# Weaving a shared expert's late steps into the tile loop of a mixture of experts

## The chip, the cores and the metric

The kernel runs on one core of a Trainium2 chip. Its metric is the device time of one execution in microseconds (us), as the median of several runs. A profiled execution gives the trace: each instruction's start and length on TensorE (PE, with its weight loads as PEld), VectorE (DVE), ScalarE (ACT) and GpSimd (POOL), the DMA transfers, and TensorE's granted clock. SP is the engine that only issues DMAs and waits.

## The reference

The model is one "macaron" block on x of shape 4 x 512 x 256 (4 batches of 512 tokens, 2048 tokens in all): half a feed-forward layer, attention, half a feed-forward layer, each behind a layer norm and added to x. The feed-forward layer has a shared expert and 16 routed experts, of which each token takes two:

```python
router_logits = flat @ router_w.T
probs = jax.nn.softmax(router_logits, axis=-1)
topk_w, topk_idx = jax.lax.top_k(probs, TOP_K)        # TOP_K = 2, 16 experts
topk_w = topk_w / jnp.sum(topk_w, axis=-1, keepdims=True)
shared = jax.nn.silu(flat @ shared_gate_w) * (flat @ shared_up_w) @ shared_down_w   # 256 -> 256 -> 256
...
h = jax.nn.silu(g) * u                                 # per expert, 256 -> 128
dn = jax.lax.ragged_dot(h, down_w, group_sizes)        # 128 -> 256
routed = jnp.zeros_like(flat).at[sorted_tok].add(sorted_w[:, None] * dn)
...
x = x + 0.5 * ffn(layernorm(x))
x = x + attention(layernorm(x))
x = x + 0.5 * ffn(layernorm(x))
```

All of it is in float32. The change touches only the second feed-forward layer, which ends the kernel.

## The kernel before, in words

The kernel is raw: each engine has its own program, written out in order, and the programs meet only in semaphores. An engine that waits holds up everything behind the wait in its program; nothing reorders the work.

Float32 products are made of three matmuls (`product`, lines 1543 to 1549): each operand is held as a high half and a low half, and high by high, high by low and low by high are added up in a bank. So every operand first needs a high half, written by ScalarE as a rounded copy, and a low half, written by VectorE as the difference.

The second feed-forward layer goes through these stages, with f = 1 in the functions:

- Tokens are routed, and their normalized rows scattered to a table in DRAM that is sorted by expert (`to_experts`). The table is read back as 48 tiles of 128 rows, in 24 pairs. The tiles are sorted so that those that hold rows of the first three batches come first.
- The tile loop (`tiles`, one version on each of PE, ACT and DVE). In iteration p TensorE does four things in order: it transposes the rows of pair p+1 (line 1647), multiplies pair p by its experts' gate and up weights (line 1661), transposes the hidden tile of pair p-1 (line 1670), and multiplies pair p-2 by the down weights (line 1683). ScalarE writes the high half of x of pair p+1 (line 775), the silu of pair p (782), the high half of h of pair p-1 (787), and evicts the result of pair p-2 (793, counted by the semaphore `r_ev`). VectorE writes the low half of x of pair p+1 (1217), the product of silu and up (1226), and the low half of h of pair p-1 (1234). SP stores each evicted pair to DRAM (399).
- The gathers (`fetch`, line 527): GpSimd issues one indirect DMA for each of the 4 batches x 2 choices x 4 blocks of 128 tokens, 32 in all, in program order, each of 128 rows of 1 KB. `stored` waits until the pairs that a batch needs are in DRAM; how many that are is computed on the chip and read from memory. The gathers also wait for counts of evicted pairs, which spread them out in time. Gathers of one batch land in a place in SBUF that some earlier step has left.
- Combining (`combine_block`, line 1247): VectorE multiplies each gathered block by its weight and adds it to x; two blocks make half an output DMA of SP (line 506).
- The shared expert (`gate_up`, `shared`, `shared_mul`, `shared_hi`, `shared_lo`, `down`, `shared_add`) has 4 steps, one for each batch, with two pieces of gate and up in each (pieces 0 to 7, one for each 128 hidden columns). Steps 0 and 1 run ahead of the tile loop. Steps 2 and 3 run behind it: pieces 4 and 5, then 6, the down of step 2, piece 7, the down of step 3. In between VectorE combines batches 1, 2 and 3; the shared adds of step 3 are the last thing that it does.

PSUM has eight banks. In the tile loop the transposes of x alternate between banks 0 and 1, gate and up between 2 and 3, the transposes of h between 4 and 5, and the results between 6 and 7. The late shared steps use the same banks when the loop is over.

Of the kernel before, what the change touches and what calls it, by code (L numbers as in the profile page):

```python
# [5 lines left out]
P = 128  # L6
# [15 lines left out]
KT = D // P  # L22
# [58 lines left out]

SLOW_FROM = 9

# [64 lines left out]
def build(nc, t):  # L148
    with ExitStack() as ctx:  # L149
# [67 lines left out]
        m.yx = R[:, O_Z:O_Z + TOPK * QB * D].bitcast(F32).rearrange("p (k t d) -> p k t d", k=TOPK, t=QB)  # L217
# [24 lines left out]
        m.rk_sb = c.cut(QB * NE)  # L242
        m.raw = Rw[:, 0:2 * 4 * PART].rearrange("p (c b n) -> p c b n", c=2, b=4)
# [64 lines left out]

def shared_place(m, f, k):
    if k < 2 * EARLY[f]:  # L310
        return m.sg_first[:, k % 2].rearrange("p (i d) -> p i d", i=2)
    return m.sg_later[:, k % 2]

LANDING = {(0, 0): 0, (0, 2): 2, (0, 3): 3, (1, 0): 0, (1, 1): 1}


def landing(m, f, b, k, i):

    if (f, b) in LANDING:
        q, half = LANDING[f, b], i % 2
        at = q * S + half * D
        return m.xT[:, k, i // 2, at:at + D].bitcast(F32)
    if (f, b) == (1, B - 1):
        return m.yx[:, k, i, :]
    return m.yb[:, 0, k, i, :]
# [37 lines left out]
def sync_program(nc, sp, t, m, s):  # L365
# [133 lines left out]
    for b in range(B):  # L499
        out_v = t["out"][b * S:(b + 1) * S, :].rearrange("(p t) d -> p t d", p=P)  # L500
        for h in range(2):
            sp.wait_ge(s["comb1"], 2 * b + h + 1)
            if b == B - 1:
                sp.wait_ge(s["x_add"], 4 * QB - 1 + h)
# [7 lines left out]
def pool_program(nc, pool, m, s):  # L512
# [197 lines left out]
    for j in range(TOPK * QB):  # L710
        pool.wait_ge(s["r_ev"], NPAIR + SLOW_FROM + 12 + j // 2)
# [11 lines left out]
def act_program(nc, act, t, m, s):  # L723
# [35 lines left out]
    def shared(f, k):  # L759
        act.wait_ge(s["gu"], 2 * QB * f + k + 1)  # L760
        wait(act, s["h_lo"], 2 * QB * f + k - 1)
        nc.scalar.activation(shared_place(m, f, k), halves(bank[4 + k % 2][:]), ACT.Silu).then_inc(s["silu"], 1)

    def shared_hi(f, k):
        act.wait_ge(s["h"], 2 * QB * f + k + 1)
        wait(act, s["dn"], 2 * QB * f + 2 * (k // 2))
        nc.scalar.activation(halves(m.hT[:, k % 2, 0, :]), shared_place(m, f, k), ACT.Copy).then_inc(s["h_hi"], 1)

    def tiles(f):
        for p in range(-1, NPAIR + 2):  # L770
            if p + 1 < NPAIR:
# [3 lines left out]
                nc.scalar.activation(m.xsT[:, b, 0].rearrange("p j n -> p (j n)"), bank[b][:], ACT.Copy)\  # L775
                    .then_inc(s["r_xhi"], 1)
            if 0 <= p < NPAIR:
# [4 lines left out]
                nc.scalar.activation(m.hr[:, b], gate, ACT.Silu).then_inc(s["r_silu"], 1)  # L782
            if 0 <= p - 1 < NPAIR:
# [3 lines left out]
                nc.scalar.activation(m.hrT[:, b, 0, :], bank[4 + b][:, 0:2 * P], ACT.Copy)\  # L787
                    .then_inc(s["r_hhi"], 1)
            if 0 <= p - 2:
# [3 lines left out]
                nc.scalar.activation(m.dnb[:, b], bank[6 + p % 2][:], ACT.Copy).then_inc(s["r_ev"], 1)  # L793

# [178 lines left out]
    for k in range(2 * EARLY[1], 2 * QB):  # L973
        shared(1, k)
        shared_hi(1, k)
# [3 lines left out]
def dve_program(nc, dve, m, s):  # L979
# [214 lines left out]
    def shared_mul(f, k):  # L1194
        dve.wait_ge(s["silu"], 2 * QB * f + k + 1)
        sg = shared_place(m, f, k)
        v_.tensor_tensor(sg, halves(bank[shared_banks(f, k // 2)[0] + k % 2][:]), sg, ALU.mult).then_inc(s["h"], 1)

    def shared_lo(f, k):
        j, sg = k % 2, shared_place(m, f, k)  # L1200
        dve.wait_ge(s["h_hi"], 2 * QB * f + k + 1)
        v_.tensor_tensor(halves(m.hT[:, j, 1, :]), sg, halves(m.hT[:, j, 0, :].bitcast(F32)), ALU.subtract)\  # L1202
            .then_inc(s["h_lo"], 1)

    def shared_add(f, step):
        for i in range(2):
            dve.wait_ge(s["dn"], 2 * QB * f + 2 * step + i + 1)
            x2 = X[:, QB * step + 2 * i:QB * step + 2 * i + 2, :].rearrange("p t d -> p (t d)")
            v_.scalar_tensor_tensor(out=x2, in0=bank[shared_banks(f, step)[1] + i][:], scalar=0.5, in1=x2, op0=ALU.mult, op1=ALU.add)\  # L1209
                .then_inc(s["x_add"], 1)  # L1210

    def tiles(f):
        for p in range(-1, NPAIR + 1):
            if p + 1 < NPAIR:
                b = (p + 1) % 2
                dve.wait_ge(s["r_xhi"], NPAIR * f + p + 2)
                v_.tensor_tensor(m.xsT[:, b, 1].rearrange("p j n -> p (j n)"), bank[b][:],
# [4 lines left out]
            if 0 <= p < NPAIR:  # L1222
# [3 lines left out]
                v_.tensor_tensor(m.hr[:, b], up, m.hr[:, b], ALU.mult).then_inc(s["r_h"], 1)  # L1226
            if p in range(B * TOPK):
# [3 lines left out]
            if 0 <= p - 1:  # L1231
                b = (p - 1) % 2
                dve.wait_ge(s["r_hhi"], NPAIR * f + p)
                v_.tensor_tensor(m.hrT[:, b, 1, :], bank[4 + b][:, 0:2 * P], m.hrT[:, b, 0, :].bitcast(F32),
                                 ALU.subtract).then_inc(s["r_hlo"], 1)
            for j in COMBINE_AT.get(p, ()):
                combine_block(f, 0, j // QB, j % QB)

    def combine_block(f, b, k, i):

        if i == 0:
            dve.wait_ge((m.y_first, m.y_in)[k][b], 16 * QB * (f + 1))
            if k == 0 and (f, b) != (1, B - 1):
                dve.wait_ge(s["x_add"], 2 * QB * f + 2 * (b + 1))
# [292 lines left out]
    st.settle()  # L1537
    shared_add(1, 3)
# [13 lines left out]
def pe_program(nc, pe, m, s):  # L1552
# [74 lines left out]

    def tile_words(f):
# [5 lines left out]
    def tiles(f, word):  # L1634
# [3 lines left out]
        for p in range(-1, NPAIR + 2):  # L1638
            if p + 1 < NPAIR:
                b = (p + 1) % 2  # L1640
                wait(pe, s["r_xlo"], NPAIR * f + p)
                pe.wait_ge(m.xs_in[(p + 1) % (NT // 2)], XS_F * f + 32 * ((p + 1) // (NT // 2) + 1))
                for j in range(2):
                    i = 2 * (p + 1) + j
                    for kt in range(KT):
                        at = (j * KT + kt) * P
                        last = nc.tensor.transpose(bank[b][:, at:at + P], m.rows[:, i % NT, kt * P:(kt + 1) * P], ident)
# [17 lines left out]
            if 0 <= p - 1 < NPAIR:  # L1665
                b = (p - 1) % 2
                pe.wait_ge(s["r_h"], NPAIR * f + p)
                wait(pe, s["r_hlo"], NPAIR * f + p - 2)
                for j in range(2):
                    last = nc.tensor.transpose(bank[4 + b][:, j * P:(j + 1) * P], m.hr[:, b, j, :], ident)  # L1670
                last.then_inc(s["r_ht"], 1)
            if 0 <= p - 2:
# [13 lines left out]
                last.then_inc(s["r_dn"], 1)  # L1686
# [328 lines left out]
```

## Time and profile before

| | us |
|---|---|
| median of 3 runs | 1169.43 (1169.2 to 1169.79) |
| the profiled execution, its own time | 1169.36 |
| its span, first to last instruction | 1167.2 |
| TensorE busy | 1085.8 (93%) |
| VectorE busy | 875.7 (75%) |
| ScalarE busy | 726.9 (62%) |
| GpSimd busy | 341.5 (29%) |

TensorE's mean granted clock is 0.979 of full speed. The span is what the trace shows; the rest of the time lies around it. Busy shares are means over stages that have different limits: for a change at the end of the kernel, the stretch from about 1114 us (pair 16 of the second layer's tile loop) to the end is to be read by itself, engine by engine. Matmuls are pipelined, so that the start of the next one says more than a length.

### The profile page before, as it was taken

To read this page: it belongs to the slowest core of one execution; us is meant where nothing else is said; L and a number is where in the kernel's file an instruction comes from. 1 tells how busy PE (TensorE), PEld (TensorE's weight loads), DVE (VectorE), ACT (ScalarE), POOL (GpSimd) and SP (SyncE) were. 2 spreads that over 40 slices of the span, in tenths; PEclk is the share of its full clock that TensorE was granted. 3 is DMA by queue.
4 is the path that set the end of the run, shared out by engine and by line. 5 is a ranking of instruction groups with operands and counts; after the bars stand their busy time and mean duration, and the time that the engine had idled before them with its cause. 6 is when DMAs were issued, how large, how long until landed. Compare 5 with 4: busy or idle time off the path is not lost. (4 is left out here: it accounts for less than half of the span.)

```text
span 1167.2 us, 20308 instructions
## 1 busy us (share of the span) xinstructions
PE 1085.8 (93%) x6338; PEld 943.9 (81%) x6338; DVE 875.7 (75%) x1935; ACT 726.9 (62%) x1485; POOL 341.5 (29%) x402
## 2 busy tenths in 40 slices
PE   5659989999999999999999999999999999987996
PEld 4559977787878878888888888888888888776995
DVE  7866569877777787777778787777778778767766
ACT  4626536766666766677667666766776666643662
POOL 2731288400013553400154340014200104432044
PEclk9779999999999999999999999999999999998999
DMA  9958533100028914830273470002000003274755
GB/s 307 320 190 252 160 115 113 33 1 1 1 72 289 338 50 156 302 111 1 95 260 120 149 271 1 1 19 83 1 1 1 1 1 128 79 266 161 216 182 172
DMA packets 64503, 146.46 MB, mean 125 GB/s; under 512 B 7312, under 2 KB 48912, under 8 KB 63120
## 3 DMA queue, kind: packets, MB, share of 16 engines
q1 hardware_dynamic: 57808, 121.04, 31.1%
q0 software_dynamic: 6288, 18.88, 4.8%
q10 hardware_dynamic: 304, 5.24, 1.3%
q8 instruction: 55, 0.90, 0.3%
q14 instruction: 48, 0.39, 0.1%
HBM read 107.39 MB, written 78.91 MB: 160 GB/s over the span
## 5 line engine op out<-in xcount | busy, mean ns | idle before, releaser
L1546 PE MATMUL bank<-R 128*128 128x512 f32 (+2 forms) x1056 | 401.2, 380 | 23.2 <-DVE R L1202 10.4
L1548 PE MATMUL bank<-R 128*128 128x512 f32 (+2 forms) x1056 | 380.2, 360 | 0.0
L1547 PE MATMUL bank<-R 128*128 128x512 f32 (+2 forms) x1056 | 379.5, 359 | 0.0
L1546 PEld LDWEIGHTS bank<-R 128*128 128x128 f32 x1056 | 204.8, 194 | 53.3 <-DVE R L1202 12.1
L1548 PEld LDWEIGHTS bank<-R 128*128 128x128 f32 x1056 | 204.2, 193 | 29.0
L1547 PEld LDWEIGHTS bank<-R 128*128 128x128 f32 x1056 | 205.3, 194 | 23.0
L1368 DVE TENSOR_REDUCE soft<-bank 128x1 f32<-128x512 f32 x256 | 174.9, 690 | 65.0 <-PE bank L1548 63.1
L869 ACT ACTIVATE work<-bank,soft 128x512 f32<-128x512 f32 x256 | 175.4, 687 | 56.0 <-DVE soft L1368 55.6
L1361 DVE SCALAR_TENSOR_TENSOR R<-bank,bias,R 128x512 fp32r<-128x512 f32 x192 | 143.2, 748 | 67.3 <-ACT R L863 65.8
L880 ACT ACTIVATE R<-bank 128x512 fp32r<-128x512 f32 x256 | 139.1, 597 | 67.6 <-PE bank L1774 67.4
L1381 DVE TENSOR_TENSOR R<-bank,R 128x512 fp32r<-128x512 f32 x256 | 167.6, 678 | 3.2 <-ACT R L880 1.0
L1774 PE MATMUL bank<-cst,work 128*128 128x128 f32 x1024 | 133.9, 273 | 13.5 <-issue 11.7
L863 ACT ACTIVATE R<-bank,bias 128x512 fp32r<-128x512 f32 x128 | 88.1, 689 | 83.3 <-PE bank L1548 83.3
L1774 PEld LDWEIGHTS bank<-cst,work 128*128 128x128 f32 x1024 | 114.9, 140 | 30.0 <-issue 22.3
L1782 PE MATMUL bank<-R 128*128 128x512 f32 x256 | 100.4, 392 | 0.0
L1784 PE MATMUL bank<-R 128*128 128x512 f32 x256 | 99.8, 390 | 0.0
L1783 PE MATMUL bank<-R 128*128 128x512 f32 x256 | 99.6, 389 | 0.0
L586 POOL CAST R<-work 128x256 fp32r<-128x256 f32 x64 | 26.2, 410 | 246.2 <-PE bank L1548 139.3
L874 ACT ACTIVATE work<-work,soft 128x512 f32<-128x512 f32 x128 | 87.7, 720 | 1.6 <-DVE soft L1373 1.6
L519 POOL DMA_INDIRECT xs_dram<-work,pos x64 | 69.2, 1081 | 61.5 <-DVE pos L1084 42.2
L527 POOL DMA_INDIRECT R<-y_tiles,gpos x48 | 47.2, 983 | 110.7 <-ACT work L793 58.6
L1377 DVE TENSOR_SCALAR work<-work,soft 128x512 f32<-128x512 f32 x128 | 75.9, 593 | 4.5
(158 smaller groups left out, 1571.8 us busy)
## 6 DMA issues: line engine op xcount, KB each, us to landing
xs_dram<-in_empty SPq DMA_DIRECT2D x16, 2176.0 KB, 13.1
work<-in_parts SPq DMA_DIRECT2D x64, 256.0 KB, 4.1
work<-in_ffn_w SPq DMA_DIRECT2D x34, 384.0 KB, 4.6
work<-xs_dram SPq DMA_DIRECT2D x96, 128.0 KB, 2.6
y_tiles<-work SPq DMA_DIRECT2D x48, 256.0 KB, 2.8
w_dram<-work SPq DMA_DIRECT2D x16, 768.0 KB, 4.0
R<-w_dram SPq DMA_DIRECT2D x16, 768.0 KB, 6.7
y_tiles<-in_empty ACTq DMA_DIRECT2D x2, 2176.0 KB, 13.9
```

The costliest lines, as they stand in the source:

```text
L869: nc.scalar.activation(m.Pm[:, qb, :], bank[2 + qb % 2][:], ACT.Exp, bias=m.mx[:, qb:qb + 1], scale=1.0, accum_out=m.sm[:, qb:qb + 1]).the ...
L880: nc.scalar.activation(m.PT[:, 0, kb, :], bank[4 + kb % 2][:], ACT.Copy).then_inc(s["t_hi"], 1)
L1361: v_.scalar_tensor_tensor(out=dst[:, 1, :], in0=bank[bk][:], scalar=m.bias[:, which, h:h + 1], in1=dst[:, 0, :].bitcast(F32), op0=ALU.add, ...
L1368: v_.reduce_max(m.mx[:, qb:qb + 1], bank[2 + qb % 2][:], AX_X, negate=True).then_inc(s["max"], 1)
L1381: v_.tensor_tensor(m.PT[:, 1, kb, :], bank[4 + kb % 2][:], m.PT[:, 0, kb, :].bitcast(F32), ALU.subtract)\
L1546: nc.tensor.matmul(out, ah, bh, start=(i == 0 and first), stop=False)
L1547: nc.tensor.matmul(out, ah, bl, start=False, stop=False)
L1548: last = nc.tensor.matmul(out, al, bh, start=False, stop=(i == n - 1))
L1774: ins = nc.tensor.transpose(bank[4 + kb % 2][:, qb * P:(qb + 1) * P], m.Pm[:, qb, kb * P:(kb + 1) * P], ident)
L1782: nc.tensor.matmul(bank[1][:], vh, ph, start=(kb == 0), stop=False)
L1783: nc.tensor.matmul(bank[1][:], vh, pl, start=False, stop=False)
L1784: ins = nc.tensor.matmul(bank[1][:], vl, ph, start=False, stop=(kb == QB - 1))
```

## The change

The late shared steps leave their place behind the tile loop and are put into its iterations 16 to 23, at the end of each program's iteration: a piece of gate and up (12 matmuls, `woven`) behind iterations 16, 17, 20 and 21, and half a down (12 matmuls, `woven_down`) behind 18, 19, 22 and 23. From pair 16 on the transposes of x use bank 0 alone and those of h bank 4 alone (`tile_banks`), each with one more wait for the bank; banks 1 and 5 go to the woven pieces. ScalarE's and VectorE's shares of a piece are put into the same and the next iteration: the silu and the product behind the piece's iteration, the high and low halves behind the silu and the product of the next pair.

The storage moves with it. The shared hidden values lie in a staging area (`sg_woven`) in place of the last rows' buffers; their high and low halves in batch 1's part of the transposed x (`woven_half`). So batch 1's gathers now land in batch 2's part of it, and wait for 6 pieces in place of 4; batch 3's land in batch 3's part, and wait for all 8 pieces at once, in place of the loop's last down product and a piece at a time. The counts that gathers of batches 1 and 2 wait for change from `j // 2` to `j // 3`, and batch 2's from 12 to 11. VectorE combines batch 0 in two runs of four blocks in iterations 21 and 22 (before, in three runs in 21 to 23), batch 1 in iterations 23 and 24, and batches 2 and 3 behind the loop; the shared adds come in the iterations of the half downs, so that all of them are done before a batch is combined.

```diff
+COMBINE_TWO = {21: (0, 0), 22: (0, 1), 23: (1, 0), 24: (1, 1)}
+WOVEN = {16: 4, 17: 5, 20: 6, 21: 7}
+WOVEN_DOWN = {18: (2, 0), 19: (2, 1), 22: (3, 0), 23: (3, 1)}
+WEAVE = 16
...
+def tile_banks(f, p):
+    return (0, 4) if f == 1 and p >= WEAVE else (p % 2, 4 + p % 2)
...
-LANDING = {(0, 0): 0, (0, 2): 2, (0, 3): 3, (1, 0): 0, (1, 1): 1}
+LANDING = {(0, 0): 0, (0, 2): 2, (0, 3): 3, (1, 0): 0, (1, 1): 2, (1, 3): 3}
...
     stored(1, 1)
-    pool.wait_ge(s["gu"], 2 * QB + 4)
+    pool.wait_ge(s["gu"], 2 * QB + 6)
     for j in range(TOPK * QB):
-        pool.wait_ge(s["r_ev"], NPAIR + SLOW_FROM + 8 + j // 2)
+        pool.wait_ge(s["r_ev"], NPAIR + SLOW_FROM + 8 + j // 3)
         fetch(1, 1, j)
     stored(1, 2)
     pool.wait_ge(s["r_xt"], NPAIR + MOST)
     for j in range(TOPK * QB):
-        pool.wait_ge(s["r_ev"], NPAIR + SLOW_FROM + 12 + j // 2)
+        pool.wait_ge(s["r_ev"], NPAIR + SLOW_FROM + 11 + j // 3)
         fetch(1, 2, j)
     stored(1, 3)
-    pool.wait_ge(s["r_dn"], 2 * NPAIR)
+    pool.wait_ge(s["gu"], 4 * QB)
     for j in range(TOPK * QB):
-        pool.wait_ge(s["gu"], 3 * QB + 1 + j // 2)
         fetch(1, 3, j)
...
+            if f == 1 and p - 1 in WOVEN:                 # ScalarE, behind the silu of pair p
+                shared_hi(1, WOVEN[p - 1])
...
+            if f == 1 and p in WOVEN:                     # ScalarE, end of iteration p
+                shared(1, WOVEN[p])
...
-    for k in range(2 * EARLY[1], 2 * QB):
-        shared(1, k)
-        shared_hi(1, k)
...
+            if f == 1 and p - 1 in WOVEN:                 # VectorE, behind the product of pair p
+                shared_lo(1, WOVEN[p - 1])
...
+            if f == 1 and p in WOVEN:                     # VectorE, end of iteration p
+                shared_mul(1, WOVEN[p])
+            if f == 1 and p in WOVEN_DOWN:
+                step, i = WOVEN_DOWN[p]
+                shared_add_half(1, step, i, (1, 5)[i])
+            if f == 0:
+                for j in COMBINE_AT.get(p, ()):
+                    combine_block(0, 0, j // QB, j % QB)
+            elif p in COMBINE_TWO:
+                combine_half(1, *COMBINE_TWO[p])
...
-    shared_h(1, 4)
-    combine_half(1, 1, 0)
-    shared_h(1, 5)
-    combine_half(1, 1, 1)
-    shared_h(1, 6)
-    shared_add(1, 2)
-    combine_half(1, 2, 0)
-    shared_h(1, 7)
-    combine_half(1, 2, 1)
-    combine_half(1, 3, 0)
-    combine_half(1, 3, 1)
-    dve.wait_ge(s["comb1"], 2 * B)
-    st.settle()
-    shared_add(1, 3)
+    for b in (2, 3):
+        combine_half(1, b, 0)
+        combine_half(1, b, 1)
...
+    def woven(k):
+        j, tok = k % 2, slice(k // 2 * S, (k // 2 + 1) * S)
+        if k == 2 * EARLY[1]:
+            pe.wait_ge(s["r_xlo"], NPAIR + WEAVE)
+            pe.wait_ge(s["r_hlo"], NPAIR + WEAVE)
+        pe.wait_ge(s["h"], 2 * QB + k)
+        pe.wait_ge(s["x_add"], 2 * QB + 2 * (k // 2))
+        for g, out in ((0, bank[5]), (1, bank[1])):
+            last = product(nc, out[:], [(Wg[0][:, kt, g, j * P:(j + 1) * P], Wg[1][:, kt, g, j * P:(j + 1) * P],
+                                         xT[:, 0, kt, tok], xT[:, 1, kt, tok]) for kt in range(KT)])
+        last.then_inc(s["gu"], 1)
+
+    def woven_down(step, i):
+        pe.wait_ge(s["h_lo"], 2 * QB + step * 2 + 2)
+        for qb in (2 * i, 2 * i + 1):
+            tok = slice(qb * P, (qb + 1) * P)
+            last = product(nc, bank[(1, 5)[i]][:, (qb % 2) * D:(qb % 2 + 1) * D],
+                           [(woven_half(m, k, 0)[:, tok], woven_half(m, k, 1)[:, tok], Wd[0][:, k, :], Wd[1][:, k, :])
+                            for k in range(2)])
+        last.then_inc(s["dn"], 1)
...
-                wait(pe, s["r_xlo"], NPAIR * f + p)
+                wait(pe, s["r_xlo"], NPAIR * f + p + (f == 1 and p + 1 > WEAVE))
...
-                wait(pe, s["r_hlo"], NPAIR * f + p - 2)
+                wait(pe, s["r_hlo"], NPAIR * f + p - 2 + (f == 1 and p - 1 > WEAVE))
...
+            if f == 1 and p in WOVEN:                     # TensorE, end of iteration p
+                woven(WOVEN[p])
+            if f == 1 and p in WOVEN_DOWN:
+                woven_down(*WOVEN_DOWN[p])
...
-    gate_up(1, 4)
-    gate_up(1, 5)
-    pe.wait_ge(s["r_ev"], 2 * NPAIR)
-    gate_up(1, 6)
-    down(1, 2)
-    gate_up(1, 7)
-    down(1, 3)
```

## Rows read from the trace of the kernel before

**Rows 1.** Table of stretches: busy us (instructions) per engine, clock, DMA share, GB/s.
```profile
1114.63:1139.12 24.49, 24.34 (x204) 23.73 (x203) 14.79 (x34) 14.94 (x34) 12.32 (x14) 1.00 0.55 165
1139.12:1164.64 25.52, 18.71 (x98) 15.81 (x96) 17.46 (x36) 5.40 (x9) 13.72 (x14) 0.93 0.53 169
```
**Rows 2.** VectorE in order of time, the end: start, length, line, operation, count.
```profile
1163.33 1.29 DVE L1209 SCALAR_TENSOR_TENSOR X<-bank,X 128x512 f32<-128x512 f32 x2
```
**Rows 3.** TensorE in order of time, iteration 21 of the tile loop.
```profile
1128.63 0.60 PE L1647 MATMUL bank<-cst,work 128*128 128x128 f32 x4
1128.99 0.36 PE L1546 MATMUL bank<-R 128*128 x1
...
1130.49 0.38 PE L1670 MATMUL bank<-cst,work 128*128 128x128 f32 x2
...
1131.43 0.60 PE L1647 MATMUL bank<-cst,work 128*128 128x128 f32 x4
```
**Rows 4.** ScalarE in order of time, iteration 21, then a late shared piece.
```profile
1130.69 0.38 ACT L782 ACTIVATE work<-bank 128x256 f32<-128x256 f32 x1 [0.78 <-PE bank L1548]
1130.97 0.38 ACT L787 ACTIVATE R<-bank 128x256 fp32r<-128x256 f32 x1
1131.63 0.60 ACT L793 ACTIVATE work<-bank 128x512 f32<-128x512 f32 x1 [0.28 <-PE bank L1548]
...
1142.07 0.60 ACT L762 ACTIVATE work<-bank 128x512 f32<-128x512 f32 x1 [2.15 <-PE bank L1548]
1143.42 0.63 ACT L767 ACTIVATE R<-work 128x512 fp32r<-128x512 f32 x1 [0.76 <-DVE work L1197]
```
**Rows 5.** VectorE in order of time, iteration 21, then a late shared piece.
```profile
1129.95 0.69 DVE L1217 TENSOR_TENSOR R<-bank,R 128x512 fp32r<-128x512 f32 x1 [0.89 <-ACT R L775]
1131.11 0.42 DVE L1226 TENSOR_TENSOR work<-bank,work 128x256 f32<-128x256 f32 x1 [0.47 <-ACT work L782]
1131.45 0.41 DVE L1234 TENSOR_TENSOR R<-bank,R 128x256 fp32r<-128x256 f32 x1
...
1144.09 0.73 DVE L1202 TENSOR_TENSOR R<-work,R 128x512 fp32r<-128x512 f32 x1 [0.70 <-ACT R L767]
1144.74 1.66 DVE L1247 SCALAR_TENSOR_TENSOR X<-R,wt,X 128x256 f32<-128x256 f32 x4
```
**Rows 6.** GpSimd in order of time, gathers of batches 1, 2 and 3.
```profile
1132.50 0.97 POOL L527 DMA_INDIRECT R<-y_tiles,gpos  x1 [0.61 <-ACT work L793]
1133.78 0.95 POOL L527 DMA_INDIRECT R<-y_tiles,gpos  x1 [0.30 <-issue]
1136.59 0.95 POOL L527 DMA_INDIRECT work<-y_tiles,gpos  x1 [1.87 <-DMA y_tiles<-work]
...
1145.35 1.08 POOL L527 DMA_INDIRECT work<-y_tiles,gpos  x1 [0.30 <-issue]
1146.73 0.95 POOL L527 DMA_INDIRECT R<-y_tiles,gpos  x1 [0.30 <-issue]
...
1155.94 0.95 POOL L527 DMA_INDIRECT R<-y_tiles,gpos  x1 [0.30 <-issue]
```
**Rows 7.** What reads or writes `y_tiles`, 1136 to 1167 us: landing times.
```profile
DMA to landing us min/median/max: 2.7/3.3/4.6
```
**Rows 8.** TensorE in order of time, the late shared steps behind the loop.
```profile
1139.12 0.40 PE L1546 MATMUL bank<-R 128*128 128x512 f32 x1
...
1141.87 0.39 PE L1546 MATMUL bank<-R 128*128 128x512 f32 x1
...
1149.98 0.28 PE L1546 MATMUL bank<-R 128*128 128x256 f32 x1
...
1151.42 0.40 PE L1546 MATMUL bank<-R 128*128 128x512 f32 x1
...
1158.05 0.39 PE L1546 MATMUL bank<-R 128*128 128x256 f32 x1 [3.72 <-DVE R L1202]
```
**Rows 9.** Table of stretches, the end.
```profile
1160.00:1162.00 2.00, 2.00 (x11) 2.00 (x11) 1.54 (x4) 0.00 (x0) 0.00 (x0) 0.50 0.52 195
```

More of the change, by code:

```diff
@@ L761, in shared @@
         wait(act, s["h_lo"], 2 * QB * f + k - 1)
-        nc.scalar.activation(shared_place(m, f, k), halves(bank[4 + k % 2][:]), ACT.Silu).then_inc(s["silu"], 1)
+        gate = bank[4 + k % 2]
+        if f == 1 and k >= 2 * EARLY[1]:
+            gate = bank[5]
+        nc.scalar.activation(shared_place(m, f, k), halves(gate[:]), ACT.Silu).then_inc(s["silu"], 1)
     def shared_hi(f, k):
@@ L766, in shared_hi @@
         wait(act, s["dn"], 2 * QB * f + 2 * (k // 2))
-        nc.scalar.activation(halves(m.hT[:, k % 2, 0, :]), shared_place(m, f, k), ACT.Copy).then_inc(s["h_hi"], 1)
+        hi = woven_half(m, k, 0) if f == 1 and k >= 2 * EARLY[1] else m.hT[:, k % 2, 0, :]
+        nc.scalar.activation(halves(hi), shared_place(m, f, k), ACT.Copy).then_inc(s["h_hi"], 1)
     def tiles(f):
@@ L1196, in shared_mul @@
         sg = shared_place(m, f, k)
-        v_.tensor_tensor(sg, halves(bank[shared_banks(f, k // 2)[0] + k % 2][:]), sg, ALU.mult).then_inc(s["h"], 1)
+        up = bank[1] if f == 1 and k >= 2 * EARLY[1] else bank[shared_banks(f, k // 2)[0] + k % 2]
+        v_.tensor_tensor(sg, halves(up[:]), sg, ALU.mult).then_inc(s["h"], 1)
     def shared_lo(f, k):
@@ L1201, in shared_lo, with shared_add_half @@
         dve.wait_ge(s["h_hi"], 2 * QB * f + k + 1)
-        v_.tensor_tensor(halves(m.hT[:, j, 1, :]), sg, halves(m.hT[:, j, 0, :].bitcast(F32)), ALU.subtract)\
-            .then_inc(s["h_lo"], 1)
+        hi, lo = (woven_half(m, k, l) if f == 1 and k >= 2 * EARLY[1] else m.hT[:, j, l, :] for l in range(2))
+        v_.tensor_tensor(halves(lo), sg, halves(hi.bitcast(F32)), ALU.subtract).then_inc(s["h_lo"], 1)
+    def shared_add_half(f, step, i, bk):
+        dve.wait_ge(s["dn"], 2 * QB * f + 2 * step + i + 1)
+        x2 = X[:, QB * step + 2 * i:QB * step + 2 * i + 2, :].rearrange("p t d -> p (t d)")
+        v_.scalar_tensor_tensor(out=x2, in0=bank[bk][:], scalar=0.5, in1=x2, op0=ALU.mult, op1=ALU.add)\
+            .then_inc(s["x_add"], 1)
     def shared_add(f, step):
         for i in range(2):
[L1207 to L1210, printed above, removed]
+            shared_add_half(f, step, i, shared_banks(f, step)[1] + i)
     def tiles(f):
@@ L1233, in tiles @@
                 dve.wait_ge(s["r_hhi"], NPAIR * f + p)
[L1234 to L1237, printed above, removed]
+                v_.tensor_tensor(m.hrT[:, b, 1, :], bank[tile_banks(f, p - 1)[1]][:, 0:2 * P],
+                                 m.hrT[:, b, 0, :].bitcast(F32), ALU.subtract).then_inc(s["r_hlo"], 1)
+            if f == 1 and p in WOVEN:
[8 more added lines that the diff above has]
+                combine_half(1, *COMBINE_TWO[p])
     def combine_block(f, b, k, i):
@@ L1242, in combine_block @@
             dve.wait_ge((m.y_first, m.y_in)[k][b], 16 * QB * (f + 1))
-            if k == 0 and (f, b) != (1, B - 1):
-                dve.wait_ge(s["x_add"], 2 * QB * f + 2 * (b + 1))
+            if k == 0 and f == 0:
+                dve.wait_ge(s["x_add"], 2 * (b + 1))
+            elif k == 0:
+                dve.wait_ge(s["x_add"], 2 * QB + 2 * (b + 1))
             st.settle()
@@ L1646, in tiles @@
                         at = (j * KT + kt) * P
-                        last = nc.tensor.transpose(bank[b][:, at:at + P], m.rows[:, i % NT, kt * P:(kt + 1) * P], ident)
+                        last = nc.tensor.transpose(bank[bk][:, at:at + P], m.rows[:, i % NT, kt * P:(kt + 1) * P], ident)
                 last.then_inc(s["r_xt"], 1)
```

22 lines of the change are left out of this document (12 added, 10 removed).

## The prediction

> **What bounds the kernel now.** I read the table of stretches first, then the chain of waits, then each engine in order of time from pair 16 of the second FFN on (the change touches nothing earlier). In the table the reader is to see two regimes [rows 1]: in the last ten iterations of the tile loop TensorE is busy 24.34 of 24.49 us; in the late shared steps behind them 18.71 of 25.52. The chain of waits names only VectorE at the end; its last operations are the two adds of the last shared step, over at 1164.6 [rows 2]; the final output DMA takes the span from there to 1167.2, 2.6 us. The profiled run's own time is 1169.36, so 2.16 us lie around the span; the median of the runs is 1169.43, 0.07 more.
>
> One pair of tiles costs TensorE 2.80 us. With the iteration of the rows (p = 21, from 1128.63) as zero: transposes at 0, gate and up products at 0.36, transposes of the hidden tile at 1.86 and behind them the down product of pair p-2, next iteration at 2.80 [rows 3]. ScalarE starts the pair's silu at 2.06, its next operation at 2.34, and the eviction of pair p-2 at 3.00, done at 3.60 [rows 4]. VectorE runs the low half of x at 1.32, the multiply at 2.48 and the low half of h at 2.82, done at 3.23 [rows 5].
>
> GpSimd is the engine to watch. A gather that had waited for an eviction (done at 1132.23) starts 0.27 later, at 1132.50 [rows 4, 6]; its successor follows after 1.28; the first gather of the next batch comes 2.81 after that one [rows 6]; and from 1136.59 to 1155.94 sixteen gathers run with nothing to hold them, 15 intervals of 1.29. So GpSimd issues the last 16 gathers in 20 us, under TensorE's shared steps. From issue to landing they take 2.7, 3.3 and 4.6 us (least, median, most) [rows 7].
>
> **What the change does to TensorE.** It moves the shared steps' four gate-and-up pieces behind pairs 16, 17, 20 and 21 and four half downs behind 18, 19, 22 and 23; instruction counts stay. A piece of gate and up is 12 matmuls, 1139.12 to 1141.87, 2.75 us; a half down is 12, 1149.98 to 1151.42, 1.44 us [rows 8]. TensorE has no gap in the pairs, so each piece pushes all later evictions by its full length.
>
> The new waits, in order. The first piece needs bank 5, so it waits for the low half of h of pair 15, 0.43 us into the next iteration's place: with a semaphore's 0.06, a stall of 0.49. The half down behind pair 18 waits for the low half of the piece before it: ScalarE's high half queues behind the silu (2.34 + 0.63, the 0.63 from [rows 4]), VectorE needs 0.69 more [rows 5], ready at 3.76 against 2.80: a stall of 0.96. Behind pair 22 the same wait is longer, because VectorE first runs the multiply of the last piece (its silu starts some 0.2 behind the piece and takes 0.60 [rows 4], so the multiply is at 0.83; operations of this size follow each other by 0.65 [rows 5]) and then, moved here, four combining operations of 0.40 each [rows 5]; then come x's low half (0.65), the tile multiply (0.34) and the shared low half (0.69 and 0.06), ready at 4.82: a stall of 2.02.
>
> At nothing I cost the single banks: x's low half is done at 2.01 where the next transposes come at 2.80 or later (behind a woven multiply it starts at 1.43, still in time); h's low half is done 0.43 into the next iteration, whose hidden transposes come at 1.86 [rows 3]. If that cover fails, a pair grows by the lateness. The other moved pieces wait for results one iteration old. At nothing too SP's queue: the outputs stand behind the store of pair 23, which now comes near 1161, but the last output is due ten microseconds later.
>
> Starts of iterations: 16 at 1114.63; 17 at 1114.63 + 2.80 + 0.49 + 2.75 = 1120.67; 18 at 1126.22; 19 at 1126.22 + 2.80 + 0.96 + 1.44 = 1131.42; 20 at 1135.66; 21 at 1141.21; 22 at 1146.76; 23 at 1146.76 + 2.80 + 2.02 + 1.44 = 1153.02. In 23 the down of pair 21 ends 2.44 later (1.50 for the gate and up products, 0.94 for the rest; no transposes of x stand ahead [rows 3]), at 1155.46; eviction from 0.20 later for 0.60: 1156.26.
>
> **What this does to GpSimd.** The gathers are in program order, and the two last of batch 2 (j = 6, 7) wait for 9 + 11 + 6 // 3 = 22 evicted pairs, pair 21 the last: the first starts at 1156.53. Behind it stand the other one and all eight of batch 3. From the reference's inputs I counted the tiles that each batch needs: batches 0 to 3 need 9, 16, 17 and 20 pairs, so no data of pair 21 is wanted; the wait is by count, and the stores aren't late. Batch 3's own waits (16 gate-and-up pieces, at 1146.8, and pair 19's store) have passed by then. Then: 1156.53 + 1.28 + 2.81 + 7 x 1.29 = 1169.65 for the last gather, where it was 1155.94 [rows 6].
>
> The 2.81 is the largest judgment: it is 1.5 more than an interval and contains reading the counts for the next batch; in the one place where a gather has just waited for an eviction and the batch changes, as here, it shows. In the free-running stretch the same change of batch (1145.35 to 1146.73) cost an ordinary 1.38 [rows 6]. I take 2.81 and keep 1.28 as the other end.
>
> **The end.** Landing 3.3 [rows 7]: 1172.95. Four combining operations in a row take 1.66 [rows 5], with 0.06 to start: 1174.67. VectorE is through with the pairs near 1159.5 and with batches 1 and 2 (twelve operations of 0.40) near 1164.5, so nothing else is late; the two adds at the end are gone (1.3 us [rows 2]), but they stood ahead of a landing that now comes later. Output 2.6: 1177.27. Outside the span 2.16: **1179.4**, 0.85% over the median.
>
> The DMA: Bandwidth & Descriptors page of the Trainium skill, "Anatomy of one DMA", puts a GpSimd DMA at about 2.0 us plus its bytes over 436 GB/s. For a gather of 128 rows of 1 KB that is an estimate of 2.3 us, by which the sum would be 1178.4; no gather of the tail landed in under 2.7, so the sum stays with the rows.
>
> Bounds. Below: no stalls (3.47 less), the change of batch hidden (1.53 less), the quickest landing (0.6 less): 1173.8. Above: landing of 4.6 (1.3 more), and a slow clock. After TensorE stood still 3.72 us [rows 8] its granted clock was 0.50 at 1160 to 1162 [rows 9], the level of 1.2 GHz. If the stall of 2.02 did that, the 3.9 us between it and the eviction would at most double: together 1184.6.
>
> **Rivals.**
> First, the stalls are absent, since ScalarE and VectorE are idle 40% of the pairs' stretch [rows 1] and may run ahead: 1173.8 to 1176.5. Against it: the waits are a chain through two engines that begins only when the pair's silu is out.
>
> Second, the clock falls at the stalls: 1182 or more. For it, the fall [rows 9]; against it, the standstill before that was nearly twice as long, and in the pairs' stretch the clock was 1.00 throughout [rows 1].
>
> Third, faster. TensorE's 6.8 idle us of the tail are filled, and the gathers don't set the end. Then the last gather goes out no later than at 1155.94, and the time is 1155.94 + 3.3 + 1.72 + 2.6 + 2.16 = 1165.7, 3.7 us less. The Trainium skill's Trace Analysis page, "Optimization Strategy", speaks for this: where the busiest engine changes between regimes, interleaving the regimes may help. The trace does show two such regimes. What decides is the last gather's issue: with 13.4 us to run from the eviction of pair 21, the kernel gains only if that gather goes out before 1159.5, so if the eviction ends before about 1146, ten us earlier than I have it. TensorE's pieces alone (15.3 us) forbid that.
>
> Fourth, no change: TensorE hides half of the woven work (7.6 us) in slack that its modelled ends conceal, and the change of batch is hidden too (1.5): about 1170.3. Against it: no idle time in the pairs [rows 1] from which to take it.
>
> **How the numbers follow.** My forecast with its own range (1176.5 to 1182) gets 0.64; no stalls 0.14; slow clock 0.08; faster 0.06; no change 0.08. The range 1173.5 to 1183.5 holds the first two and most of the third and leaves out under 2 in 10. About 0.2% (2.3 us) is what can be told from no change: slower 0.86, same 0.08, faster 0.06.
>
> **What would show it.** In the changed trace: iterations 16 and 17 near 5.5 to 6.1 us long; TensorE waiting about 1 us for a shared low half behind pair 18 and 2 behind pair 22; the eviction of pair 21 over near 1156; ten gathers behind it, the first of batch 3 with a longer gap ahead of it, the last near 1169.6; VectorE idle before its last four operations, waiting for a landing. A last gather before 1160 makes the forecast wrong whatever the rest; so does an end set by VectorE's queue rather than by a landing.

## The result and the profile after

The changed kernel takes 1181.9 us (median, 1180.14 to 1184.52) where the kernel before took 1169.81 us (1169.2 to 1171.39) on the same chip: a ratio of 1.0104, interval 1.0091 to 1.0117. It is slower by 12.1 us; the forecast was 1179.4, slower by 10. The profiled execution took 1182.02 us, with a span of 1179.9.

The stretches of the changed kernel, as in [rows 1] (span of time, its length, busy us of PE, PEld, DVE, ACT and POOL with instructions, granted clock, DMA share, GB/s):

```profile
1114.63:1150.00 35.37, 34.20 (x245) 31.67 (x244) 16.13 (x31) 16.05 (x35) 12.61 (x14) 1.00 0.36 112
1150.00:1160.00 10.00, 7.61 (x63) 7.20 (x61) 7.67 (x19) 3.90 (x9) 6.28 (x7) 1.00 0.43 132
1160.00:1162.00 2.00, 0.74 (x4) 0.75 (x5) 2.00 (x6) 0.00 (x0) 1.39 (x3) 0.89 0.62 184
1162.00:1179.90 17.90, 0.67 (x4) 0.37 (x2) 7.29 (x18) 0.60 (x1) 7.63 (x7) 0.50 0.58 196
```

TensorE's work did move: it is through soon after 1162, and up to 1160 the granted clock was 1.00, the level of 2.4 GHz. The last 17.9 us hold 0.67 us of its work; before the change it was busy for 18.71 of the 25.52 us behind its tile loop [rows 1]. So the weaving emptied TensorE's tail, and the kernel got slower.

The instructions of TensorE that begin iteration 16 (first line) and those that it idled for (the bracket: idle us, and what ended it):

```profile
1115.91 0.60 PE L1696 MATMUL bank<-cst,work 128*128 128x128 f32 x4
1119.24 0.47 PE L1571 MATMUL bank<-R 128*128 128x512 f32 x1 [0.38 <-issue]
1131.34 0.39 PE L1571 MATMUL bank<-R 128*128 128x256 f32 x1 [0.79 <-DVE R L1224]
1152.91 0.39 PE L1571 MATMUL bank<-R 128*128 128x256 f32 x1 [1.74 <-DVE R L1224]
1161.26 0.38 PE L1571 MATMUL bank<-R 128*128 x1 [1.91 <-DVE R L1260]
```

Iteration 16 starts 1.28 us later than in the execution of [rows 1] (1114.63), ahead of everything that the change touches; two runs below take that up. The next three waits are the three that the forecast named. The last one (the down product of pair 23, behind combining on VectorE) it did not name.

GpSimd's gathers (L542) from the sixth of batch 2 on; those into `work` are batch 2's, those into `R` batch 3's. They answer to [rows 6]:

```profile
1155.23 0.95 POOL L542 DMA_INDIRECT work<-y_tiles,gpos  x1 [0.30 <-issue]
1157.89 0.94 POOL L542 DMA_INDIRECT work<-y_tiles,gpos  x1 [1.71 <-ACT work L814]
1159.13 0.95 POOL L542 DMA_INDIRECT work<-y_tiles,gpos  x1 [0.30 <-issue]
1160.39 1.21 POOL L542 DMA_INDIRECT R<-y_tiles,gpos  x1 [0.30 <-issue]
1161.90 1.22 POOL L542 DMA_INDIRECT R<-y_tiles,gpos  x1 [0.30 <-issue]
1163.43 1.67 POOL L542 DMA_INDIRECT R<-y_tiles,gpos  x1 [0.30 <-issue]
1165.40 1.07 POOL L542 DMA_INDIRECT R<-y_tiles,gpos  x1 [0.30 <-issue]
...
1170.52 0.94 POOL L542 DMA_INDIRECT R<-y_tiles,gpos  x1 [0.30 <-issue]
```

The seventh gather of batch 2 (1157.89) waits 1.71 us for an eviction, that of pair 21, over at 1157.62. Nine gathers stand behind it; the last goes out at 1170.52, where it was 1155.94 [rows 6]. Then VectorE, in place of [rows 2]:

```profile
1162.62 3.43 DVE L1283 SCALAR_TENSOR_TENSOR X<-work,wt,X 128x256 f32<-128x256 f32 x8
1170.95 1.67 DVE L1283 SCALAR_TENSOR_TENSOR X<-R,wt,X 128x256 f32<-128x256 f32 x4 [4.89 <-DMA R<-y_tiles,gpos]
1173.35 1.67 DVE L1283 SCALAR_TENSOR_TENSOR X<-R,wt,X 128x256 f32<-128x256 f32 x4 [0.73 <-DMA R<-y_tiles,gpos]
```

VectorE stands idle for 4.89 and 0.73 us, both times until a gather has landed: the gathers set the end, no longer VectorE's queue. Behind the last combine SP waits twice (SP's own waits in the stretch 1150 to the end: for whom, us, times, longest):

```profile
SPq L521 <- DVE X L1283: 7.8, 3, 6.4
SPq L156 <- PEq L156: 2.6, 1, 2.6
SPq L156 <- DMA out_x<-X: 1.7, 1, 1.7
```

First for the output to land, then 2.6 us more in the end-of-program wait (L156), for TensorE's queue. In the kernel before, that last wait was 0.2 us, so it holds 2.4 us of the difference between the two profiles, and nothing of it was forecast; the same view of the kernel before:

```profile
SPq L149 <- DMA out_x<-X: 1.8, 1, 1.8
SPq L149 <- PEq L149: 0.2, 1, 0.2
```

### The profile page after: what moved, and what is told of

It is laid out like the page before. It is cut to its first block, busy times and chain, and to the rows that moved or that the text cites. A ratio compares the mean times of both kernels' runs of the same rounds, so it can differ in the third digit from the quotient of the medians.

```text
span 1179.9 us, 20307 instructions
## 1 busy us (share of the span) xinstructions
PE 1082.6 (92%) x6338; PEld 940.5 (80%) x6338; DVE 875.8 (74%) x1935; ACT 726.1 (62%) x1485; POOL 343.5 (29%) x402
## 4 chain that ended last, share of the span: by engine, by line
PE 76%; DVE 4%; issue 3%; ACT 3%; POOL 1%; POOLq 0%; DMA 0%; DVEq 0%; ACTq 0%
PE bank L1571 15%; PE bank L1573 14%; PE bank L1572 14%; PE bank L1828 10%; PE bank L1836 5%; PE bank L1838 5%; PE bank L1837 5%; PE bank L1855 2%; PE bank L1853 2%; PE bank L1854 2%; DVE R L1397 1%; ACT R L886 1%; PE bank L1696 1%; PE bank L1582 1%; ACT work L755 1%
## 5 line engine op out<-in xcount | busy, mean ns | idle before, releaser
L534 POOL DMA_INDIRECT xs_dram<-work,pos x64 | 65.9, 1030 | 62.8 <-DVE pos L1104 43.5
L542 POOL DMA_INDIRECT R<-y_tiles,gpos x48 | 47.6, 992 | 118.3 <-DMA y_tiles<-work 80.9
```

## The experiments

The question is where TensorE's gain went. The theory: the gathers of batches 2 and 3 are held by counts of evicted pairs that the woven pieces delay (pair 21's eviction), though the data were there; behind them it is the chain of gathers, 1.25 us each and one after another, that sets the end. The rival for the size: VectorE's queue of 24 combining operations, moved behind the adds of the loop, sets the end anyway, so that earlier gathers buy little.

Since iteration 16 starts at another time in every execution, each profile is also read from that start. The table gives its start, the end of VectorE's last operation and the end of the span counted from it, and the median of all runs (one run where only one was made). The times come from several sittings, in which the kernel before took 1169.7 to 1171.2; the ratios further down are each to the kernel before in the same sitting:

| kernel | iteration 16 starts | VectorE ends, from there | span ends, from there | time |
|---|---|---|---|---|
| before | 1114.63 | 49.99 | 52.57 | 1169.81 |
| changed | 1115.91 | 59.11 | 63.99 | 1181.9 |
| e1: batch 2 without counts | 1117.44 | 54.18 | 57.56 | 1176.04 |
| e2: batches 1 and 2 without counts | 1114.52 | 54.94 | 57.38 | 1174.01 |
| e3: all combining behind the loop | 1113.51 | 59.43 | 62.49 | 1178.31 |
| e4: VectorE held until all gathers are issued and landed | 1114.53 | 64.84 | 67.27 | 1183.68 (one) |
| e5: e2, combining moved forward | 1116.64 | 48.73 | 52.36 | 1170.26 |
| e6: changed, outputs last | 1116.54 | 59.13 | 66.36 | 1185.03 (one) |
| e7: e5, batch 2's outputs later | 1114.78 | 48.82 | 52.42 | 1170.48 |
| e8: changed once more | 1114.00 | 59.39 | 64.10 | 1180.11 (one) |
| e9: before once more | 1116.34 | 49.99 | 52.56 | 1170.83 (one) |
| e10: e5, batch 2's outputs held | 1116.80 | 49.44 | 53.20 | 1170.27 |

### e1 and e2: the gathers without the counts

```
-    pool.wait_ge(s["r_ev"], NPAIR + SLOW_FROM + 11 + j // 3)    # batch 2, e1 and e2
+    pool.wait_ge(s["r_ev"], NPAIR + 17)
-    pool.wait_ge(s["r_ev"], NPAIR + SLOW_FROM + 8 + j // 3)     # batch 1, e2 alone
+    pool.wait_ge(s["r_ev"], NPAIR + 16)
```

> Of the changed kernel only batch 2's counts are altered: its gathers wait for 17 evicted pairs, which is what their data needs, in place of 20, 21 and 22. Theory (the end follows the ten gathers that queue behind pair 21's eviction): the gathers of batches 2 and 3 run on from batch 1's, the last goes out some 6 us sooner (1164 to 1165 in place of 1170.5), and the time falls from 1181.9 to 1174 to 1176.5. Rival (TensorE's stalls or VectorE's queue set the end): the last gather moves, the time by less than 1.5 us.

> As the kernel before this one, and batch 1's gathers wait for 16 evicted pairs in place of 17, 18 and 19. Theory: the last gather goes out near 1159, but VectorE then has batch 2 and batch 3 to combine behind the loop until about 1169, so the end moves by no more than 1.5 us against the kernel before this one: 1173 to 1176. Rival (the end still follows the gathers): 5 us less than that kernel, 1169 to 1171.

Measured: e1 1176.04 us, ratio 1.0046 (1.0031 to 1.006) to the kernel before; e2 1174.01, 1.0033 (1.0023 to 1.0043). Counted from iteration 16, VectorE ends 4.9 and 4.2 us earlier than in the changed kernel, and the span 6.4 and 6.6 us; the difference between the two is SP's last wait for TensorE's queue, 1.0 and 0.2 us where it was 2.6, whose cause is open (see below). So the waits by count are about half of the loss of 9.1 us at VectorE's end, and by the ratios (1.0104 to 1.0046 and 1.0033) more than half of the whole.

That e2's profile shows no gain over e1's lies in part in TensorE's clock. The wait behind pair 22 is as long in e2 as in the changed kernel, but behind it the granted clock fell to 0.50, the level of 1.2 GHz, for some 3 us:

```profile
1151.51 0.39 PE L1571 MATMUL bank<-R 128*128 128x256 f32 x1 [1.73 <-DVE R L1224]
```

```profile
1152.50:1155.50 3.00, 3.00 (x16) 3.00 (x16) 1.73 (x4) 0.00 (x0) 2.32 (x3) 0.50 0.50 153
```

(The second is a stretch of e2 as in [rows 1].) Pair 21 is evicted 43.2 us behind the start of iteration 16, in e1 and in the changed kernel 41.7. The same fall stands in e4's profile (wait 1.74, clock 0.50, eviction at 43.2), and in none of the other profiles with this wait (changed, e1, e6, e8: 1.00). By these numbers e2's VectorE would have ended 1.5 us sooner without the fall, 53.4 behind iteration 16 (an estimate).

In e2 the last gather goes out at 1157.63, and VectorE's last operations have no wait in front of them any more:

```profile
1159.16 1.66 DVE L1283 SCALAR_TENSOR_TENSOR X<-R,wt,X 128x256 f32<-128x256 f32 x4
1160.74 0.42 DVE L1260 TENSOR_TENSOR R<-bank,R 128x256 fp32r<-128x256 f32 x1
1161.08 1.66 DVE L1283 SCALAR_TENSOR_TENSOR X<-R,wt,X 128x256 f32<-128x256 f32 x4
1162.66 3.44 DVE L1283 SCALAR_TENSOR_TENSOR X<-work,wt,X 128x256 f32<-128x256 f32 x8
1166.02 3.44 DVE L1283 SCALAR_TENSOR_TENSOR X<-R,wt,X 128x256 f32<-128x256 f32 x8
```

Not one bracket: each starts where the one ahead ends. VectorE's queue is now the bound, with the 12 operations of batches 1 and 2 ahead of batch 3's eight. Theory and rival are both true, one behind the other.

The batch changes here, at 1147.34 to 1148.59, with nothing to wait for:

```profile
1147.34 0.95 POOL L542 DMA_INDIRECT work<-y_tiles,gpos  x1 [0.30 <-DMA y_tiles<-work]
1148.59 0.97 POOL L542 DMA_INDIRECT R<-y_tiles,gpos  x1 [0.30 <-issue]
```

1.25 us, as between any two gathers. Another batch costs GpSimd nothing of its own.

### e3: no combining in the loop

```
-COMBINE_TWO = {21: (0, 0), 22: (0, 1), 23: (1, 0), 24: (1, 1)}
+COMBINE_TWO = {}
-    for b in (2, 3):
+    for b in range(B):
```

> The changed kernel with the combining of batches 0 and 1 taken out of iterations 21 to 24 and put behind the tile loop, ahead of batches 2 and 3. Theory: the stall behind pair 22 falls from some 2 us to 1, pair 21's eviction and the ten gathers come 1 to 1.6 us sooner, and the time falls by about as much, to 1180 to 1181, if VectorE's eight runs behind the loop still end before the last landing. Rival (VectorE's queue sets the end): 3 us slower or more, 1185 and up.

Measured: 1178.31 us, ratio 1.0065 (1.0048 to 1.0082), faster than expected. TensorE's waits in e3:

```profile
PE bank L1571 <- DVE R L1224: 1.6, 2, 0.8
PE bank L1571 <- DVE R L1260: 0.3, 1, 0.3
```

The longer of the two waits for a shared low half fell from 1.74 to 0.8 us: the four combining operations ahead of it on VectorE were 0.94 of it, as the forecast had argued (2.02 against 0.96). The last gather went out 53.06 us behind iteration 16 instead of 54.61, but its landing took 4.70 instead of 2.83, and VectorE ended no earlier from there. In the profile 1.5 us of span are won, in SP's last wait (0.8 for 2.6). So the gathers that went out sooner won nothing here, the landing took it back; the wait that fell is the one whose cause is open. The medians differ by 3.6 us, and what lies beyond the 1.5 the runs don't resolve.

### e4 and e6: what stretches batch 3's gathers

The eight gathers of batch 3 were 1.45 us apart in the changed kernel, where a free-running gather follows the last by 1.25. Two things ran beside them: VectorE's combining, and the outputs. e4 makes VectorE wait for all of batch 3 before it combines batch 2; e6 holds every output until all blocks are combined:

```
+    dve.wait_ge(m.y_in[B - 1], 2 * 16 * QB)     # e4, ahead of the combining of batch 2
+    sp.wait_ge(s["comb1"], 2 * B)      # e6, ahead of the outputs
```

> The changed kernel with VectorE's combining of batches 2 and 3 held until every gather has landed. It measures what lengthens batch 3's gathers (spaced by 1.45 us where 1.29 was forecast). Theory (VectorE's combining beside them): the spacing falls to 1.25 to 1.30, and the last gather goes out 1 to 1.5 us sooner, while the end comes 3 to 4 us later since sixteen operations follow the landing. Rival (the output DMAs): the spacing stays at 1.4 or more while batches 0 and 1 are being put out.

> The changed kernel with every output held until all blocks are combined, so that no output DMA runs beside batch 3's gathers. Theory (VectorE's combining stretches the gathers): the first four or five gathers of batch 3, beside the combining, stay at 1.4 us and more apart, the last ones 1.25, last gather at 54 to 55 us behind the start of iteration 16 as in the changed kernel (54.6). Rival (the outputs' traffic stretches them): all 1.25 apart, last gather 1.3 us earlier, and the last landing quicker than 2.8 us. In both, eight outputs instead of two stand behind the last combine, which adds to the end; by the 2.1 us that one output needed and 0.05 to 0.3 us for each further one the time is 1181 to 1184.

Measured: e4 1183.68 us, its span ending 3.3 us later from iteration 16, as expected; e6 1185.03, 1 us above its range. Batch 3's first gathers in e6, without any output in flight:

```profile
1161.03 1.21 POOL L543 DMA_INDIRECT R<-y_tiles,gpos  x1 [0.30 <-issue]
1162.55 1.22 POOL L543 DMA_INDIRECT R<-y_tiles,gpos  x1 [0.30 <-issue]
1164.07 1.67 POOL L543 DMA_INDIRECT R<-y_tiles,gpos  x1 [0.30 <-issue]
1166.04 1.08 POOL L543 DMA_INDIRECT R<-y_tiles,gpos  x1 [0.30 <-issue]
```

1.21, 1.22, 1.67, 1.08: the same as in the changed kernel to 0.01 us. The outputs have no part in it. In e4:

```profile
1160.53 1.21 POOL L542 DMA_INDIRECT R<-y_tiles,gpos  x1 [0.30 <-issue]
1162.05 1.21 POOL L542 DMA_INDIRECT R<-y_tiles,gpos  x1 [0.30 <-issue]
1163.57 0.95 POOL L542 DMA_INDIRECT R<-y_tiles,gpos  x1 [0.30 <-issue]
```

VectorE's last operation before its long wait ended at 1162.84; from the next gather on, each is 0.95 long. So the stretching comes with VectorE's work. But it doesn't come with all of it: in e3 VectorE combined from 1156.08 to 1167.8 without a pause, and of the eight gathers beside it four were longer than 1.0 us and four were 0.95. What picks them is open. e4's last gather still goes out later than in the changed kernel (55.30 us behind iteration 16 beside 54.61), against the expectation: the fall of the clock delayed the eviction that its gathers wait for by 1.5 us, and from the gather that waits to the last it takes 11.80 us instead of 12.63.

The Trainium skill's SBUF — State Buffer page, "Who interferes with whom", says that a VectorE instruction with two inputs in SBUF contends with a GpSimd instruction that reads SBUF. The combining operations have both inputs in SBUF; the traces agree as far as the stretched gathers of e4 end with them (1.21 to 0.95), and not as far as four of e3's eight were untouched.

### e5: the combining moved to where VectorE is idle

```
+COMBINE_TWO    = {18: (0, 0), 19: (0, 1), 20: (1, 1), 22: (2, 1)}     # at the end of VectorE's iteration
+COMBINE_IN_GAP = {20: (1, 0), 22: (2, 0)}                             # ahead of the shared multiply or add
 # behind the loop only: combine_half(1, 3, 0); combine_half(1, 3, 1)
 # SP: outputs of batches 0 and 1 ahead of store 21, of batch 2 ahead of store 23
```

It stands on e2. 

> As e2, and the combines of batches 0, 1 and 2 are moved forward on VectorE, into the gaps behind the shared pieces of iterations 18 to 22, so that only batch 3's eight blocks stay behind the loop; SP sends batches 0 and 1 out ahead of the store of pair 21 and batch 2 ahead of the store of pair 23. Theory (in e2 VectorE's own queue set the end: it combined from 1159.16 to 1169.46 without a wait): in e2 the last low half of h ended at 1161.15; eight blocks of 3.44 us behind it end at 1164.6 instead of 1169.46, which is 4.9 us less: 1174.0 - 4.9 = 1169.1, range 1168.0 to 1170.5, and the last wait of VectorE is for the low half's turn or none, not for a gather. Rival (gathers beside VectorE's combining are stretched, by 1.45 - 1.25 = 0.2 us each in the changed kernel's last batch): 24 gathers x 0.2 = 4.8 us later, last landing at 1165.8, last four blocks to 1167.5, 1171 to 1172.5, with a last wait for a gather. Against the kernel before on the same chip (about 1170): the theory 0.999, the rival 1.001.

Measured: 1170.26 us beside 1171.24 for the kernel before, ratio 0.9991 (0.9982 to 1.0): a tenth of a per cent faster, hardly told from no change. VectorE's end fell from 54.94 to 48.73 behind iteration 16, by 6.2 us; the span's from 57.38 to 52.36. VectorE's last two groups:

```profile
1159.72 1.67 DVE L1293 SCALAR_TENSOR_TENSOR X<-R,wt,X 128x256 f32<-128x256 f32 x4 [0.40 <-DMA R<-y_tiles,gpos]
1163.70 1.67 DVE L1293 SCALAR_TENSOR_TENSOR X<-R,wt,X 128x256 f32<-128x256 f32 x4 [2.31 <-DMA R<-y_tiles,gpos]
```

The last wait is again for a gather (2.31 us), which the theory had wrong: the queue of VectorE is out of the way, and what is left is the bare chain of gathers, the last issued at 1159.60, and its landing, 4.08 us. The rival's stretching did not come: 24 gathers ran 1.27 us apart beside six groups of combining, the longest one 1.30 us long. The two steps add up. At VectorE's end they are 4.2 us from the counts and 6.2 from VectorE's order; e5's wait behind pair 22 is 0.8 us and its clock stayed at 1.00 behind it, so 1.5 of the second belong to e2's fall of the clock and not to the order (by estimate 5.7 and 4.7). The span stands at 52.36 behind iteration 16 where the kernel before has 52.57.

### e7 and e10: the last landing

The last gather's landing was 2.83 us in the changed kernel and 4.08 in e5, where batch 2's outputs went out 0.6 us behind that gather. e7 puts them behind the store of pair 23; e10 holds them until the first combined half of batch 3.

```
+    outputs(2)                               # e7: behind store 23, in front of outputs(3)
+    sp.wait_ge(s["comb1"], 2 * B - 1)        # e10: and this in front of it
```

> As e5, but batch 2's outputs stay behind the store of pair 23, so that they no longer move beside the last gathers. Theory (output traffic lengthens the last gather's landing: 4.08 us in e5 with two outputs issued at 1160.23, beside 2.83 in the changed kernel): the last landing falls to 2.8 to 3.4 us, 0.7 to 1.3 less, which puts the ratio to the kernel before at 0.998 instead of 0.9991 (about 1169 beside 1170 to 1171). Rival (the landing is long for another reason, such as the store of pair 23 at 1161.94): it stays near 4 us and the ratio at 0.999.

> As e7, but batch 2's outputs are held until the first gathered block pair of batch 3 is finished, so that they start behind the last landing: in e7 they had been issued at 1159.65, with the last gather of 1157.74 still in flight until 1161.93. Theory (output traffic lengthens the last landing, 4.19 us there): it falls to 2.8 to 3.4 us, the last combine ends 0.8 to 1.4 us earlier counted from the start of iteration 16 (47.4 to 48.0 instead of 48.8), four outputs instead of two follow behind it, which takes 0.3 to 0.8 back; ratio 0.998 to 1.000. Rival (the three stores of the last pairs, or the chain of gathers itself, make the landing long): it stays at 4 us or more, and the ratio at 1.000 to 1.002.

Measured: e7 1170.48 us, ratio 1.0007 (0.9994 to 1.002); e10 1170.27, 0.9997 (0.9986 to 1.0007). e7 told nothing apart: the store of pair 23 came out earlier too, and the outputs still went out at 1159.65 with the gather of 1157.74 in flight. In e10 batches 0 and 1 are put out from 1153.26 on, and no further output moves before 1165.48, SP's transfers being

```profile
1157.58 4.01 SPq L417 DMA_DIRECT2D y_tiles<-work  x3
1165.48 1.82 SPq L430 DMA_DIRECT2D out_x<-X  x4
```

and yet VectorE, which ends at 1164.57 its wait for the gather issued at 1159.72,

```profile
1164.57 1.67 DVE L1293 SCALAR_TENSOR_TENSOR X<-R,wt,X 128x256 f32<-128x256 f32 x4 [3.14 <-DMA R<-y_tiles,gpos]
```

puts the landing at 4.8 us. So it can be long without the outputs, and that theory falls. What is left beside the last gathers in e10 are the three stores of pairs 21 to 23; they were not moved in any run. They aren't needed either: in e3 the last store was issued at 1157.9 and took at most 3.5 us to land, and the gather of 1166.57, with an output of 1166.3 in flight, took 4.70. Nor is every transfer beside it enough: in the changed kernel an output issued at 1167.0 needed 5.4 us and so was in flight until about 1172.4, and the gather of 1170.52 landed in 2.83. The cause stays open.

### e8 and e9: the same two kernels once more

> The changed kernel once more, to see whether the start of iteration 16 (1115.91 in its profile, 1114.63 in the profile of the kernel before) belongs to the kernel or to the execution. Theory (it belongs to the execution: the edit of the tables or of VectorE's order changes nothing ahead of iteration 16): it comes at another time, off by 0.3 us or more, anywhere from 1113.5 to 1117.5, and the last gather still 54.6 (54.3 to 54.9) us behind it. Rival (it belongs to the kernel): 1115.9 within 0.2 us again.

> The kernel before once more, for the same question from its side. Theory (execution): iteration 16 starts off 1114.63 by 0.3 us or more, and the span ends 52.6 us behind it (52.3 to 52.9). Rival (kernel): 1114.6 within 0.2 us.

Iteration 16 of the changed kernel, then of the kernel before, in these executions:

```profile
1114.00 0.60 PE L1696 MATMUL bank<-cst,work 128*128 128x128 f32 x4
```

```profile
1116.34 0.60 PE L1647 MATMUL bank<-cst,work 128*128 128x128 f32 x4
```

1.9 us earlier than the first time for the one, 1.7 later for the other; the start belongs to the execution. Counted from it the last gather of the changed kernel is at 54.65 (54.61 the first time), and the span ends at 64.10 and 52.56 (63.99 and 52.57). So the change costs 11.4 to 11.5 us from there on, steady to 0.1. Over the twelve profiles of the table the start runs from 1113.51 to 1117.44, so a difference of a few us between the spans of two single profiles of this kernel says nothing.

## Why the prediction was right, and where it missed

The direction and the mechanism held: slower, because ten gathers stand behind one wait that counts evictions, and the woven pieces delay that eviction. That the time came out within 2.6 us of the forecast is in part luck, since terms that were off by up to 2.3 us have different signs. From iteration 16 on, forecast against trace:

| step | forecast | trace |
|---|---|---|
| wait of the first piece | 0.49 | 0.38 |
| wait behind pair 18 | 0.96 | 0.79 |
| wait behind pair 22 | 2.02 | 1.74 |
| pair 21 evicted, behind the start of 16 | 41.63 | 41.71 |
| gather that waits for it | 41.90 | 41.98 |
| from it to the last gather | 13.12 | 12.63 |
| landing of the last gather | 3.3 | 2.83 |
| from the last combine to the end of the span | 2.6 | 4.88 |
| outside the span | 2.16 | 2.12 |

The waits come out 0.11 to 0.28 shorter than forecast (the trace counts them as idle time of TensorE, from an end that is modelled); the eviction at 41.71 shows that the sum of pieces and waits was right to 0.1.

Four terms missed.

- **The change of batch.** The forecast took 2.81 us, the "largest judgment"; it was 1.26. The gather after that gap is in [rows 6] with its own bracket, which says that a store of a pair had ended 1.87 us of it: a wait for data, not the price of a change of batch. The free-running change of 1.38 a few rows on was the one to take. e2's 1.25 confirms it. 1.55 us too much.
- **The spacing of batch 3's gathers.** 7 x 1.29 in the forecast, 10.13 us in the trace, 1.1 too little. The rows for 1.29 were gathers of the same kind, but beside a VectorE that combined four operations at a time, with other work or idle time between; e4 and e6 show the stretching to come with VectorE's work and not with the outputs.
- **The landing**, 0.5 us too much, within the bounds that were given.
- **The end of the program.** 2.6 us in the forecast, 4.88 in the trace. The output itself took as long as before; behind it SP waited 2.6 us for TensorE's queue, 2.4 in e8, and 0.2 in the kernel before. The forecast carried over "2.6 from the last operation to the end" as one block, without looking at what it was made of. Of the 11.4 us that the change costs from iteration 16 on, 9.1 stand at VectorE's end, where the forecast's chain leads, and 2.3 here. Why TensorE's queue, whose last product was evicted from 1162.70 on, is that late in the changed kernel, 0.8 to 1.4 us late in e1, e3, e5 and e7, and 0.2 in e2, e4, e6 and e10, no run explains.

So the forecast of 1179.4 is met by 1182.02 as follows: 1.28 from the start of iteration 16 in this execution; -0.93 for the gathers, the landing and what lies between to the end of the last combine; +2.28 at the end; -0.04 outside the span. Between the medians the same reckoning (1181.9 - 63.99 - 2.12 beside 1169.81 - 52.57 - 2.16) leaves 0.7 us ahead of iteration 16, which the runs don't resolve.

A wait that the forecast did not name, TensorE's 1.91 us ahead of the down product of pair 23, lies on no path to the last gather: only the store of pair 23 and the outputs stood behind it, and the last output waited for VectorE.

The rivals. *No stalls* is refuted by the three waits. *The clock falls* did not happen in the changed kernel's two profiles, where the granted clock stayed at 1.00 behind the stall of 1.74 us; the 0.89 of 1160 to 1162 comes when only pair 23 is left, which no gather waited for. But the rival is real: in e2 and e4, with the same loop on TensorE, the clock fell to 0.50 behind the same stall and put pair 21's eviction 1.5 us later, less than the 3.9 that the forecast's bound allowed for. So that the forecast's path held at full clock belongs to these executions; how often it falls in executions without a profile is not known. *No change* and *faster* needed the last gather before 1159.5; it went out at 1170.52. The Trainium skill's Perfetto Trace Analysis page, "Optimization Strategy", says that interleaving regimes with different busiest engines may improve performance. Here it did not: e2 and e5 show that even with the counts lowered to what the data need (16 and 17 pairs) and VectorE's order mended, interleaving ends level with the kernel before (1170.26 beside 1171.24), since behind TensorE two more bounds stood, VectorE's queue and the chain of gathers, and the second leaves 0.2 us of gain in the profiles.

## What to carry to other kernels

Before work is moved to fill the busiest engine's gaps, look at what else is paced by that engine's progress: a wait that counts evictions is a clock, and whatever lengthens the loop slows it, even where the data it guards are long there. In a tail the next bound has to be priced too: behind the 16.8 us of TensorE's work that were moved (four pieces of 2.75 and four half downs of 1.44) stood VectorE's queue, and behind that 24 gathers at 1.25 us each. A price read from one gap in a trace needs the question what ended that gap; the same event in a free-running stretch is the better row.

## What the runs showed of the hardware that was not expected

- A gather on GpSimd is 0.94 us long and 1.25 apart when nothing is in its way, also across a change of batch; beside VectorE's work single ones took 1.0 to 1.7 us, while others beside the same kind of work took 0.95.
- The last gather landed in 2.83 and 3.07 us in the changed kernel's two profiles, in 2.80 in e6 and in 2.74 in e4; in e1, e3, e5, e7 and e10 it took 4.08 to 5.07. In the latter five it goes out beside other transfers of SP's, in e10 only stores of the last pairs, in e3 only outputs; but the changed kernel's was beside an output too. What makes it long is open.
- The end-of-program wait for TensorE's queue ranged from 0.2 to 2.6 us, and repeated for the same kernel (2.6 and 2.4; 0.2 and 0.2).
- Behind one and the same wait of TensorE (1.73 to 1.74 us, behind pair 22) the granted clock stayed at 1.00 in four profiles (changed, e1, e6, e8) and fell to 0.50 for some 3 us in two (e2, e4), at a price of 1.5 us.
